# A routed decoder layer: the first bias folded into v's bias with a covariance for the variance, 12 and 16 tiles per scatter group, ranks ahead of the residual

**Profile.** One profiled execution on the slowest core, in us unless ns is written; L12 is line 12 of the kernel. 1 busy time (PEld: TensorE's weight loads), 2 busy tenths in 40 slices (PEclk: granted clock), 3 DMA queues, 4 the chain that ended last, 5 costly groups with the idle time before them and its releaser, 6 DMA issues.

```text
span 199.2 us, 4127 instructions
## 1 busy us (share of the span) xinstructions
PE 143.8 (72%) x1218; PEld 125.5 (63%) x1218; DVE 146.6 (74%) x648; ACT 103.6 (52%) x260; POOL 114.0 (57%) x134
## 2 busy tenths in 40 slices
PE   0796897968778489959899499681897986990000
PEld 0475675656657278859899399581897976990000
DVE  0987999999999958856458669208559999999720
ACT  2376888797878365364766425534244562562000
POOL 7000007777777777777710038777777777787710
PEclk9999999999999957996999969999599996998555
DMA  5699999941111138789778989986543323222520
GB/s 176 175 292 368 378 405 381 393 185 56 53 53 58 54 129 230 238 245 306 250 276 267 309 256 259 348 288 212 161 155 84 81 53 92 56 53 92 163 76 0
DMA packets 25062, 38.37 MB, mean 193 GB/s; under 512 B 3888, under 2 KB 11344, under 8 KB 25040
## 3 DMA queue, kind: packets, MB, share of 16 engines
q1 hardware_dynamic: 16800, 22.55, 34.8%
q0 software_dynamic: 3584, 7.35, 12.4%
q10 hardware_dynamic: 4656, 8.21, 11.2%
HBM read 20.27 MB, written 17.83 MB: 191 GB/s over the span
## 4 chain that ended last, share of the span: by engine, by line
DVE 27%; PE 22%; POOL 16%; issue 10%; SPq 8%; DMA 6%; ACT 6%; POOLq 1%; ACTq 1%; DVEq 0%
POOL yg L486 16%; SPq L419 5%; DVE stats L743 4%; PE pPT L1038 4%; DVE xres L905 3%; DMA xc<-xrows 3%; PE pN L1038 2%; DMA pack_a<-in_pack_a 2%; PE pV L1038 2%; DVE idx L853 2%; PE pO L1076 2%; DVE xres L736 2%; DVE xres L805 2%; DVE mv L750 1%; PE pXQ L995 1%
## 5 line engine op out<-in xcount | busy, mean ns | idle before, releaser
L475 POOL DMA_INDIRECT xrows<-xn,ridx x56 | 54.3, 969 | 41.9 <-DVE ridx L922 26.4
L486 POOL DMA_INDIRECT yg<-yrows,yidx x56 | 55.9, 999 | 33.1 <-issue 16.8
L1038 PE MATMUL pPT<-W_all,xcT 128*128 (+1 forms) x88 | 14.4, 316 | 5.8 <-DVE xcT L814 4.8
L805 DVE SCALAR_TENSOR_TENSOR xres<-yg,gate,xres 128x128 f32<-128x128 f32 x56 | 15.7, 345 | 3.7 <-DMA yg<-yrows,yidx 3.1
L1038 PEld LDWEIGHTS pPT<-W_all,xcT 128*128 128x128 f32 x88 | 13.0, 227 | 6.6 <-DVE xcT L814 5.0
L563 ACT ACTIVATE xn<-xres,nmr,rstd 128x128 f32<-128x128 f32 x32 | 13.2, 482 | 1.9 <-DVE nmr L884 1.5
L743 DVE BATCH_NORM_STATS2 stats<-xres 128x6 f32<-128x128 f32 x64 | 13.9, 279 | 0.3
L526 ACT ACTIVATE yc<-pPT 128x512 f32<-128x512 f32 x11 | 6.5, 593 | 14.1 <-PE pPT L1038 13.7
L794 DVE TENSOR_TENSOR xres<-xres,scaled_y 128x512 f32<-128x512 f32 x16 | 11.1, 693 | 2.3 <-ACT scaled_y L599 1.0
L1076 PE MATMUL pO<-v,probT 128*128 128x129 f32 x48 | 8.2, 310 | 4.8 <-ACT probT L552 4.8
L1038 PE MATMUL pV<-W_all,xcT 128*128 128x128 f32 (+1 forms) x80 | 10.7, 277 | 0.0
(11 more groups left out here) (182 smaller groups left out, 384.5 us busy)
## 6 DMA issues: line engine op xcount, KB each, us to landing
yrows<-yc ACTq DMA_DIRECT2D x30, 256.0 KB, 4.0
xrows<-zeros SPq DMA_DIRECT2D x2, 2048.0 KB, 20.0
xc<-xrows SPq DMA_DIRECT2D x16, 256.0 KB, 3.9
xc<-xrows SPq DMA_DIRECT2D x56, 64.0 KB
out<-xres SPq DMA_DIRECT2D x8, 256.0 KB, 2.1
xrows<-xn,ridx POOLq DMA_INDIRECT x56
yg<-yrows,yidx POOLq DMA_INDIRECT x56, 2.6
ctxT<-in_ctx_T SPq DMA_DIRECT2D x3, 256.0 KB, 3.9
```

The lines of the kernel that those rows point to most:

```text
L475: pool.indirect_dma_start(xrows[g], bass.IndirectOffsetOnAxis(ap=ridx[:, t, k:k + 1], axis=0), xn[:, t, :], None).then_inc(scat[g], 16)
L486: pool.indirect_dma_start(yg[:, t, k, :], None, yrows[g], bass.IndirectOffsetOnAxis(ap=yidx[:, t, k:k + 1], axis=0)).then_inc(yg_in[q][k], 16)
L805: last = dve.scalar_tensor_tensor(xres[:, t, :], yg[:, t, k, :], gate[:, t, k:k + 1], xres[:, t, :], ALU.mult, ALU.add)
L1038: last = pe.matmul(y_bank(n)[:, j * D:(j + 1) * D], xcT[n % 4][:, j * P:(j + 1) * P], W_all[:, ds(cols[j], D)], start=True, stop=True)
```

**Timings so far.**

| what | value |
|---|---|
| time, median of 3 runs | 200.09 us (199.47 to 203.24) |
| the profiled execution | 201.01 us, span 199.2 us |
| VectorE (DVE) busy | 146.6 us, 74% |
| TensorE (PE) busy | 143.8 us, 72% |
| GpSimd (POOL) busy | 114.0 us, 57% |
| ScalarE (ACT) busy | 103.6 us, 52% |
| mean granted TensorE clock | 0.899 |

**Reference program.**

```python
x = x + proj_b                                   # first attention: zero context, bias alone
h = layernorm(x)
q, k, v = h @ Wq.T + bq, ctx @ Wk.T + bk, ctx @ Wv.T + bv
x = x + softmax(q @ k.T / sqrt(128)) @ v         # per batch, 64 x 64
h = layernorm(x)
rw = softmax(h @ router_w.T)                     # 32 experts
vals, idx = top_k(rw, 2)
x = x + sum over the two chosen experts e of vals_e * (h @ expert_weights[e])
```

**Change tried.**

- `proj_b` is no longer added to `xres` on VectorE. It is added once to v's bias rows (the probabilities of a row sum to one). The first layernorm's variance is then taken of x and corrected: a matmul of the transposed rows with `projb_cov` gives twice the covariance, and one small VectorE operation per step adds it and subtracts the bias's own variance.
- The first group has 12 tiles and 14 pieces, the second 16 tiles and 16 pieces. A group's counts and tables are made in the step of its last quad, also for the second group.
- The rank matmuls stand before the products of probabilities and v, and VectorE makes the row indices (`pick`, `row_all`, `ridx`) ahead of the residual. ScalarE releases `xn` to GpSimd by the tile, not the quad.
- The gates of the routed tiles, their exponentials and index places are at other pieces of the piece loop; the last routed quad is gathered, added and stored by the tile.

```diff
@@ -41,8 +41,8 @@
 ROUTED = NQ - 1
 LC = 4
 RING = 4
-GROUP_QUADS = [range(4), range(4, ROUTED)]
-GROUP_TILES = [range(quads[0] * TQ, (quads[-1] + 1) * TQ) for quads in GROUP_QUADS]
+GROUP_TILES = [range(12), range(12, ROUTED * TQ)]
+GROUP_END = [(ts[-1] // TQ) for ts in GROUP_TILES]
 MOST_TILES = max(len(ts) for ts in GROUP_TILES)
...
-            for q in [*range(4), NQ - 1, *range(4, ROUTED)]:
+            for q in [*range(4), NQ - 1, *range(4, ROUTED - 1)]:
                 if q < ROUTED:
                     sp.wait_ge(res_done, q + 1)
                 else:
                     sp.wait_ge(dense_done, E)
                 sp.dma_start(out[:, tiles(q), :], xres[:, tiles(q), :]).then_inc(res_out, 16)
-            sp.wait_ge(res_out, 16 * NQ)
+            for j in range(TQ):
+                t = (ROUTED - 1) * TQ + j
+                sp.wait_ge(last_done, j + 1)
+                sp.dma_start(out[:, t, :], xres[:, t, :]).then_inc(res_out, 16)
+            sp.wait_ge(res_out, 16 * (NQ - 1 + TQ))
 
...
@@ -465,27 +475,34 @@
 
 
             for q in range(ROUTED):
-                g = group_of(q)
-                if q == GROUP_QUADS[g][0]:
-                    pool.wait_ge(pad_done[g], 16)
-                pool.wait_ge(xn_done, q + 1)
-                pool.wait_ge(ridx_done, q + 1)
                 for t in range(q * TQ, (q + 1) * TQ):
+                    g = group_of_tile(t)
+                    if t == GROUP_TILES[g][0]:
+                        pool.wait_ge(pad_done[g], 16)
+                    if t % TQ == 0:
+                        pool.wait_ge(ridx_done, q + 1)
+                    pool.wait_ge(xn_done, t + 1)
                     for k in range(TOPK):
                         pool.indirect_dma_start(xrows[g],
                                                 bass.IndirectOffsetOnAxis(ap=ridx[:, t, k:k + 1], axis=0),
                                                 xn[:, t, :], None).then_inc(scat[g], 16)
-            for q in range(ROUTED):
-                g = group_of(q)
-                if q == GROUP_QUADS[g][0]:
-                    pool.wait_ge(yidx_done, g + 1)
-                    for s in range(RING):
-                        pool.wait_ge(y_out[s], stores_of(s, GROUP_PIECES[g][-1] + 1))
+            for g in range(NGRP):
+                pool.wait_ge(yidx_done, g + 1)
+                for s in range(RING):
+                    pool.wait_ge(y_out[s], stores_of(s, GROUP_PIECES[g][-1] + 1))
+                for q in range(ROUTED - 1):
+                    for k in range(TOPK):
+                        for t in range(q * TQ, (q + 1) * TQ):
+                            if t in GROUP_TILES[g]:
+                                pool.indirect_dma_start(yg[:, t, k, :], None, yrows[g],
+                                                        bass.IndirectOffsetOnAxis(ap=yidx[:, t, k:k + 1], axis=0)
+                                                        ).then_inc(yg_in[q][k], 16)
+            for j in range(TQ):
+                t = (ROUTED - 1) * TQ + j
                 for k in range(TOPK):
-                    for t in range(q * TQ, (q + 1) * TQ):
-                        pool.indirect_dma_start(yg[:, t, k, :], None, yrows[g],
-                                                bass.IndirectOffsetOnAxis(ap=yidx[:, t, k:k + 1], axis=0)
-                                                ).then_inc(yg_in[q][k], 16)
+                    pool.indirect_dma_start(yg[:, t, k, :], None, yrows[1],
+                                            bass.IndirectOffsetOnAxis(ap=yidx[:, t, k:k + 1], axis=0)
+                                            ).then_inc(yg_last[j][k], 16)
...
@@ -550,9 +567,6 @@
                     act.wait_ge(probT_ps, b + 1)
                     wait(act, pv_ps, b)
                     act.activation(probT[:, :], pPT[:, :], ACT.Copy).then_inc(probT_done, 1)
-                if i == NQ:
-                    put(0)
-                    put(1)
                 if i == NQ + 1:
                     put(3)
                     act_copy(5)
@@ -560,9 +574,11 @@
                     act.wait_ge(nmr_done, d + 1)
                     for j in range(TQ):
                         t = d * TQ + j
-                        last = act.activation(xn[:, t, :], xres[:, t, :], ACT.Identity,
-                                              bias=nmr[:, j:j + 1], scale=rstd[:, 1, i * TQ + j:i * TQ + j + 1])
-                    last.then_inc(xn_done, 1)
+                        act.activation(xn[:, t, :], xres[:, t, :], ACT.Identity, bias=nmr[:, j:j + 1],
+                                       scale=rstd[:, 1, i * TQ + j:i * TQ + j + 1]).then_inc(xn_done, 1)
+                if i == NQ:
+                    put(0)
+                    put(1)
                 if i == NQ + 1:
                     put(4)
                 if p is not None:
@@ -575,20 +591,20 @@
                     last.then_inc(scaled_done, 1)
                 if a is not None:
                     add_proj_bias_T(a)
-                if i == NQ:
-                    put(2)
                 if b is not None:
                     act.wait_ge(xnT_ps, b + 1)
                     act.activation(xnT[:, :], pN[:, :], ACT.Copy).then_inc(xnT_done, 1)
+                if b is not None:
+                    act.wait_ge(logit_ps, b + 1)
+                    act.activation(logit[:, tiles(b), :], lg_ps, ACT.Copy).then_inc(logit_done, 1)
                 if p is not None:
                     act.wait_ge(v_ps, p + 1)
                     wait(act, pv_ps, p)
                     act.activation(v[:, :, 0:D], pV[:, :].rearrange("p (t d) -> p t d", t=TQ), ACT.Copy).then_inc(v_done, 1)
                 if norm_round(i + 1):
                     norm_root(i + 1)
-                if b is not None:
-                    act.wait_ge(logit_ps, b + 1)
-                    act.activation(logit[:, tiles(b), :], lg_ps, ACT.Copy).then_inc(logit_done, 1)
+                if i == NQ:
+                    put(2)
 
...
-            for n in range(5, ALL_PIECES):
+            for n in range(FRONT_PIECES + 1, ALL_PIECES):
+                if n == GROUP_START[1]:
+                    act_copy(n + (n + 1) % 2)
                 if n % 2 == 1 and n + 2 in GROUP_PIECES[where(n)[0]]:
                     act_copy(n + 2)
-                if n == GROUP_START[1]:
-                    act_copy(n + 1)
                 put(n)
-                if n == 7:
+                if n == 6:
                     act.wait_ge(lin_done, 1)
                     act.activation(lexp[:, tiles(ROUTED), :], lexp[:, tiles(ROUTED), :], ACT.Exp).then_inc(lexp_done, 1)
-                if n == 14:
+                if n == 10:
                     act.wait_ge(xn_last_ps, 1)
                     act.activation(xnT[:, :], pR[:, :], ACT.Copy).then_inc(xn_last_done, 1)
-                if n == GROUP_START[1] + 9:
+                if n == 18:
                     act.wait_ge(lin_done, 2)
                     act.activation(lexp[:, 0:ROUTED * TQ, :], lexp[:, 0:ROUTED * TQ, :], ACT.Exp).then_inc(lexp_done, 1)
...
@@ -638,9 +654,11 @@
             def split_value_bias():
 
                 dve.wait_ge(pack_b_sem, 16)
-                dve.tensor_copy(bv_high[:, :], bv_rows).then_inc(prep_step, 1)
+                dve.tensor_tensor(bias_rows[:, :], bv_rows, projb_t, ALU.add).then_inc(bias_rows_done, 1)
+                dve.wait_ge(bias_rows_done, 1)
+                dve.tensor_copy(bv_high[:, :], bias_rows[:, :]).then_inc(prep_step, 1)
                 dve.wait_ge(prep_step, 5)
-                dve.tensor_tensor(bv_rest[:, :], bv_rows, bv_high[:, :], ALU.subtract).then_inc(prep_step, 1)
+                dve.tensor_tensor(bv_rest[:, :], bias_rows[:, :], bv_high[:, :], ALU.subtract).then_inc(prep_step, 1)
                 dve.wait_ge(prep_step, 6)
...
-            def add_proj_bias(q):
-                dve.wait_ge(x_in[load_of(X_LOADS, q)], 16)
-                dve.tensor_tensor(xres[:, tiles(q), :], xres[:, tiles(q), :],
-                                  projb_t.unsqueeze(1).to_broadcast([P, TQ, D]), ALU.add).then_inc(x1_done, 1)
-
             def norm_stats(q, w):
 
-                dve.wait_ge(x2_done if w else x1_done, q + 1)
+                if w:
+                    dve.wait_ge(x2_done, q + 1)
+                else:
+                    dve.wait_ge(x_in[load_of(X_LOADS, q)], 16)
                 for j in range(TQ):
                     last = dve.bn_stats(stats[:, w, j, :], xres[:, q * TQ + j, :])
                 return last
@@ -748,6 +764,12 @@
                 for w in range(lo, hi):
                     for j in range(TQ):
                         last = dve.bn_aggr(mv[:, w, j, :], stats[:, w, j, :])
+                if lo == 0:
+                    last.then_inc(aggr_done, 1)
+                    dve.wait_ge(aggr_done, i + 1)
+                    dve.wait_ge(cov_ps, i + 1)
+                    last = dve.scalar_tensor_tensor(mv[:, 0, :, 1], mv[:, 0, :, 1], projb_mv[:, 1:2], co_ps,
```

(265 more changed lines are left out.)

4 lines of the change are left out of this document (1 added, 3 removed).

**After the run.** Run time went up by 5.4%.

The changed kernel took 212.0 us (median of 4 runs, 209.77 to 216.27), the kernel before 200.8 us in the same session. The ratio is 1.054, with a 95% interval of 1.040 to 1.069: slower by 5.4%, about 11 us, where 194.4 us had been forecast. The profiled execution took 212.56 us, with a span of 210.8 us (before 199.2 us) and a mean granted TensorE clock of 0.859 (before 0.899).

What follows compares the result with a forecast made beforehand. GpSimd's back-to-back gathers were taken to set the end, with VectorE bounding the attention steps. Gains of 2.7 + 2.0 + 1.0 = 5.7 us from 200.1 us gave 194.4 us, between 190.5 and 199.0 us.

Steps and rivals of the forecast that it cites:

- GpSimd's gathers set the end, and the time moves with the first gather: At the end: 56 back-to-back gathers, 1.28 us each; time falls by the first gather's move forward plus the tail's loss.
- The second group's last store: Before the second group's gathers: issued near 138 us instead of 144.5 us, landing just in time as the first group's gathers end.
- Each attention step loses the bias addition, pays 0.3 us for the ranks and 0.15 us for the covariance, and so gains 0.25 us: VectorE in the attention steps: 0.68 us addition removed, new waits deducted, 0.25 us counted for each of eight steps, 2.0 us.
- The ranks ahead of the products of v make VectorE wait 0.3 us: In each attention step: VectorE waits some 0.3 us for the ranks, counted against the removed bias addition.
- Tables move between steps at no net gain: In the attention steps: making tables in other steps was counted as no net gain.
- Two pieces fewer ahead of the first gather give 2.7 us: Before the first gather: its group's last store is piece 13 and not 15, so it starts 2.7 us earlier.
- The tail loses 1.0 us: After the last landing: one tile instead of four is added, 3 x 0.35 us = 1.0 us less.
- The strongest way to the other side: Ranks stretch each step by 0.7 us, second group stored 5 us late, GpSimd idles: about 201 us; no chance of its own.

**Why the prediction was wrong.**

The main cause of the 11 us is the 32 covariance matmuls on TensorE, with the waits that they bring. Without them and with all else as changed the kernel took 203.6 us and not 212.0 us: 8.5 us of the 11.2 us. The two traces show where. The first gather starts 9.0 us later with these matmuls (127.8 and 118.8 us). The first copy of transposed probabilities, where the attention steps begin, is 3.0 us later (19.1 and 16.1 us), the next three steps take 31.0 us and not 26.7 us, and the last four 43.6 us and not 41.7 us.

At the start the first two sets of four stand in the chain of waits that ended last, with 1.80 and 1.13 us:

```profile
7.47 1.80 PE pXQ L1031 x8
9.27 1.92 PE pCK L1133 x2
...
14.73 1.13 PE pXQ L1031 x8
15.86 0.57 PE pV L1195 x4
```

In each of the next three steps TensorE works almost without a gap, 9.6 us of 10.4 us in the third, and its granted clock falls from 1.00 to 0.50 for about 3.4 us. In that stretch of the third step two value tiles and the keys take 1.20 and 1.91 us. In the kernel without the covariances they run at full clock:

```profile
39.57 0.69 PE L1191 MATMUL pV<-pack_b,ctxT 128*128 128x128 f32 x4
40.09 1.02 PE L1129 MATMUL pCK<-ctxT,prep 128*128 128x512 f32 x2
```

The difference is 1.4 us, the most that the lower clock can have cost there on these rows. How much of the 4.3 us of the three steps it did cost is not settled. With the ranks put back behind the scores the same three steps ran at 1.00, at 9.2, 9.7 and 9.7 us, and the kernel was still at 211.7 us, with two later steps of 14.2 us, mostly at 0.50. And the profiled execution of the changed kernel had the lowest mean granted clock of the four (0.859, against 0.877, 0.893 and 0.896) but not the longest time (212.56 us, against 216.27, 211.45 and 209.77 us). So the removal shows that the matmuls cost 8.5 us; that the clock carries the larger part of it in the steps is argued from one trace.

Step by step:

- **GpSimd's gathers set the end, and the time moves with the first gather.** Right. The first gather moved by 10.7 us, from 117.1 to 127.8 us, and the last from 188.8 to 200.4 us, 11.6 us, which is the difference of the spans. The spacing, put at 1.28 us, is 1.30 us before (71.7 us over 55 intervals) and 1.32 us in the changed kernel. The second group's last store was issued at 149.9 us, some 12 us later than forecast but well before the first group's 24 gathers ended near 159 us, so GpSimd never idled between the groups.
- **Each attention step loses the bias addition, pays 0.3 us for the ranks and 0.15 us for the covariance, and so gains 0.25 us.** This step failed. It counted the covariance on VectorE alone, and left out four matmuls with 128x128 weights per quad, 0.8 us of TensorE per step and 2.9 us at the start. It also took for granted that VectorE, busy 8.6 us of 8.8 us, would stay the bound, though TensorE stood at 7.2 us. In place of a gain of 2.0 us over eight steps the covariances cost 8.5 us. The addition itself was not undersized: putting it back and dropping the covariances took 205.1 us against 203.6 us without either, so its removal is worth about 1.6 us in all, hardly clear of the spread.
- **The ranks ahead of the products of v make VectorE wait 0.3 us.** Without effect on the whole: with the ranks put back the time was 211.7 us against 212.0 us, though its trace has shorter steps at first and one more long step later.
- **"Tables move between steps at no net gain."** Missed, as far as one can see, though no run isolates it. Counts, ends and tables of the first group now fall into one step. In the trace of the kernel with neither covariances nor split value tiles that step is 14.0 us long, against 11.6 us for the longest step before. That is 2.4 us, and of the size by which this kernel, at 202.8 us, missed the kernel before. In the changed kernel without covariances TensorE idles before the score bias, behind VectorE's tables:

```profile
53.29 0.42 DVE L849 TENSOR_TENSOR score<-scaled,pS 128x256 f32<-128x256 f32 x1
...
53.76 1.12 PE L1134 MATMUL pS<-ctxT,prep 128*64 128x64 f32 x16 [3.27 <-DVE score L849]
```

The clock is a rival here. The 14.0 us step, from 42.8 to 56.8 us, has the lower level from 51.7 us on, to 61.9 us, and the 11.6 us step of the kernel before, from 58.7 to 70.3 us, ran at full clock (kernel with neither, then kernel before):

```profile
50.00:60.00 10.00, 5.82 (x46) 4.45 (x47) 8.05 (x55) 4.32 (x11) 7.10 (x8) 0.59 0.15 52
```

```profile
60.00:70.00 10.00, 6.37 (x71) 4.75 (x70) 9.52 (x61) 5.82 (x17) 7.58 (x8) 1.00 0.15 56
```

How the 2.4 us divide between the tables' new place and the clock stays open.
- **Two pieces fewer ahead of the first gather give 2.7 us.** Right in kind. From the last copy of probabilities to the first gather it was 36.9 us before (117.1 - 80.2), 34.1 us in the changed kernel, and 35.5 us without covariances and split tiles: 1.4 to 2.8 us. This stretch holds more than the pieces, so it does not measure them alone.
- **The tail loses 1.0 us.** It lost nothing: last gather start to the end of the span is 10.4 us in both (199.2 - 188.8, 210.8 - 200.4). The final addition is one tile, 0.35 us and not 1.14 us, but the last gather landed in 2.74 us instead of 2.46 us, and from the last store's issue to the end it took 7.2 us (before 6.7 us), though the store is a quarter as large.
- **The strongest way to the other side** was longer steps by the ranks and a second group stored too late, at about 201 us. Longer steps was right; the cause and the size were not, and the second group was not late.

The order of the value tiles is the second actor. With the four tiles together ahead of the logits the changed kernel took 207.6 us, with the same work on TensorE in steps of 9.7, 9.0 and 9.0 us, the last two at full clock. Without the covariances the same edit won only 0.8 us. In the old kernel the same 32 matmuls, with nothing that reads them, changed the time by a ratio of 1.001 (0.995 to 1.006), or by 1.8 us in the medians of all runs, and left the steps at 8.7 us. So neither the work nor the order alone lengthened the first steps much; together they did. A third part is not separated: VectorE's wait for the result. With the value tiles together the chain that ended last goes from the covariances, 0.80 us, to VectorE's small operation, and no run has the wait in the old order.

The Trainium skill, "TensorE: Matmul & The Clock Gate", Part 1 on the clock gate, says that "the default state is throttled, and activity releases the throttle". This trace does not agree for the fall seen here: the clock went from 1.00 to 0.50 at about 45.7 us while TensorE had been busy without a gap since 43.0 us. The same page's two levels, 1.2 and 2.4 GHz, agree with the granted shares of 0.50 and 1.00. The Trainium skill also says on that page, in its step-by-step part on a matmul, that the time for loading weights scales with their columns. No run here varies those columns; all these matmuls have 128. What the trace does show is that the number of streamed columns is not the main price: four matmuls of one column took 0.95 us in the changed kernel and four of 32 columns beside them 1.13 us.

What makes the clock fall stays open. TensorE was busy 9.1 of 10 us at full clock in the old order with the covariance matmuls added, and lost it in a step where it was busy 8.8 of 10.2 us with the bias added on VectorE and no covariances.

**What to carry to other kernels.**

When work leaves a bounding engine, price what replaces it on every engine, at the start of the kernel as well as in its steps, and compare with how close the next engine stands: here 7.2 us of 8.8 us plus 0.8 us of matmuls with one column. A matmul with fresh 128x128 weights is not cheap because it streams one column: 0.95 us for four, against 1.13 us with 32 columns. On TensorE, look at the granted clock by windows of half a microsecond before a longer step is put down to the added instructions, and at the clocks of all executions before it is put down to the clock: the same matmuls in three orders ran a step in 9.0 and 9.7 us at full clock and in 10.4 us with the fall.

**What was not expected of the hardware.**

- In the trace of the changed kernel the granted clock of TensorE fell to 0.50 for about 3.4 us in each of three steps, while the engine was working without a gap, and came back while it still worked. The matmuls in such a stretch took 1.4 us longer than the same ones at full clock. A fourth stretch at 0.50 lasted from 55.9 to 69.5 us.
- From the issue of the last store to the end of the span the kernel took 7.2 us with a store of 64 KB and 6.7 us with one of 256 KB. In all eight kernels it was 10.4 or 10.5 us from the start of the last gather to the end, so a smaller last store bought nothing.
